# Real score products moved into the last encoder step, with twelve value groups on GpSimd and four on VectorE

### What does this kernel compute?

```python
ar = einsum('bhnd,bhmd->bhnm', qr, kr) + einsum('bhnd,bhmd->bhnm', qi, ki)
ai = einsum('bhnd,bhmd->bhnm', qi, kr) - einsum('bhnd,bhmd->bhnm', qr, ki)
mag = sqrt(ar ** 2 + ai ** 2 + 1e-08) * HD ** (-0.5)
w = softmax(mag, axis=-1)
out_r = einsum('bhnm,bhmd->bhnd', w, vr)      # "values"
out_i = einsum('bhnm,bhmd->bhnd', w, vi)
attn_r = out_r @ Wo_r.T + bo_r                # "mixing stream" n, one for each token
attn_i = out_i @ Wo_i.T + bo_i
R = einsum('bnd,ned->bne', attn_r, int_Wr) - einsum('bnd,ned->bne', attn_i, int_Wi)
I = einsum('bnd,ned->bne', attn_r, int_Wi) + einsum('bnd,ned->bne', attn_i, int_Wr)
```

### What was edited?

- The real score products of all four tiles of half 1 are made in encoder step 3 (`r_scores`), and kept in `dots_r`; beside the streams only the imaginary and mixed products are left, of 1024 elements in place of 1536 (`late_scores`). Groups 0 and 1 of a tile's late scores move one stream earlier; those of tile 0 into the last evictions of step 3.
- The weights of each tile have a place of their own (`wts`).
- GpSimd makes all four value groups of tiles 0 to 2, VectorE those of tile 3. Before it was three of each of tiles 0 to 2, and VectorE the rest.
- SyncE's queue has the value loads and stores of half 0, and all of the stream's transfers, in a new order, and the first load of attention results for the streams is issued sooner.

```diff
--- before.py
+++ after.py
@@ -72,6 +72,11 @@
 EARLY = 2 * KD + 8 * N + (KD + KX) + 3 * KD + 4
 EARLY_STEP = EARLY // 2
 EARLY_QUADS = 28
+OWN = [(3, 0), (3, 1), (3, 2), (3, 3)]
+POOL_GROUPS = [4, 4, 4, 0]
+R_AHEAD = {2: range(0, 6), 3: range(6, 8)}
 SET0_MIX, SET1_MIX = 12 * N, 16 * N + 4
...
 SET0_ALL, SET1_ALL = HALVES * SET0_MIX + 36, HALVES * SET1_MIX + 28
@@ -189,7 +194,10 @@
         raw = place("raw", [P, RING, 512], F32)
         w_hi = place("w_hi", [P, RING, 512], F32R)
         w_lo = place("w_lo", [P, RING, 512], F32R)
+        gf_at = address[0]
         gf = place("gf", [P, 2, HALF], F32)
+        dots_r = place("dots_r", [P, BT, G, N, 8], F32, gf_at)
+        wts = place("wts", [P, BT, G * N, 8], F32, gf_at + 2 * KB)
         rows = place("rows", [P, HID], F32)
...
         weights_done = sem("weights_done")
@@ -343,9 +353,22 @@
                         sp.dma_start(buffer[:, w, c, :, :], heads_of(qkv[t0 + c, w, :, bt], g))\
                             .then_inc(loaded, 16)
-            def mix_qk(n, g):
-                item_qk(2, n, g, n + BT, (qk, qk2)[g % 2], (qk_loaded, qk2_loaded)[g % 2], 2)
+            def mix_qk(tile, g):
+                if tile == 0 and g < 3:
+                    item_qk(2, 0, g, BT)
+                else:
+                    item_qk(2, tile, g, tile + BT, (qk, qk2)[g % 2], (qk_loaded, qk2_loaded)[g % 2], 2)
+            def r_qk(i):
+                if i < 3:
+                    sp.wait_ge(products, BT * (G * N) + N)
+                else:
+                    sp.wait_ge(r_products, 2 * (i - 3) + 2)
+                for w in range(2):
+                    sp.dma_start(qk[:, w, i % 3, :, :], heads_of(qkv[2, w, :, i // G], i % G))\
+                        .then_inc(r_loaded[i % 3], 16)
...
@@ -451,35 +475,44 @@
                     step_quads(c0, e, at, q)
                     at = q
-                for q, it, g in ((4, i0, 1), (5, i0, 2), (8, i0, 3), (9, i1, 0)):
+                def out_v(it, g, nit, ng):
+                    item_out(0, it, g, it * G + g)
+                    item_v(0, nit, ng)
+                def r_loads(first, last):
+                    if e == 1:
+                        for i in range(first, last):
+                            r_qk(i)
+                for q, it, g in ((4, i0, 1), (5, i0, 2), (8, i0, 3), (9, i1, 0), (13, i1, 1)):
                     quads_to(q)
                     item_qk(0, it, g, it)
-                quads_to(13)
-                item_v(0, i0, 0)
-                item_qk(0, i1, 1, i1)
+                quads_to(14)
+                out_v(i0, 0, i0, 1)
+                quads_to(15)
+                out_v(i0, 1, i0, 2)
                 quads_to(17)
-                item_out(0, i0, 0, i0 * G + 0)
-                item_v(0, i0, 1)
+                out_v(i0, 2, i0, 3)
+                quads_to(19)
+                out_v(i0, 3, i1, 0)
+                item_qk(0, i1, 2, i1)
                 quads_to(21)
-                item_qk(0, i1, 2, i1)
-                item_out(0, i0, 1, i0 * G + 1)
-                item_v(0, i0, 2)
-                quads_to(22)
                 item_qk(0, i1, 3, i1)
-                quads_to(25)
-                item_out(0, i0, 2, i0 * G + 2)
-                item_v(0, i0, 3)
+                quads_to(24)
+                r_loads(0, 3)
+                quads_to(27)
+                out_v(i1, 0, i1, 1)
+                quads_to(28)
+                r_loads(3, 5)
                 quads_to(29)
-                item_out(0, i0, 3, i0 * G + 3)
-                item_v(0, i1, 0)
+                out_v(i1, 1, i1, 2)
+                r_loads(5, 8)
                 quads_to(30)
-                for g in range(2):
-                    item_out(0, i1, g, i1 * G + g)
-                    item_v(0, i1, g + 1)
+                out_v(i1, 2, i1, 3)
+                r_loads(8, 12)
                 quads_to(31)
-                item_out(0, i1, 2, i1 * G + 2)
-                item_v(0, i1, 3)
                 item_out(0, i1, 3, i1 * G + 3)
+                r_loads(12, 16)
...
@@ -546,60 +580,76 @@
-            def mix_stream(n, values, last=False):
-                k = n * 3 + (BT * G - 3)
-                mix_qk(n, 1)
-                if values:
-                    item_v(2, n - 1, 0)
-                mix_quads(0, n, (0, 1) if values else (1,))
-                mix_qk(n, 2)
-                mix_quads(0, n, (2,), 0, 2)
-                if values:
-                    item_out(1, n - 1, 0, k)
-                    item_v(2, n - 1, 1)
+            def late_out(tile, g):
+                item_out(1, tile, g, BT * G + G * tile + g)
+            def mix_stream(n):
+                last = n == N - 1
+                mix_quads(0, n, (1,))
+                if n:
                     store_ri(0, n - 1)
-                    own_v(n - 1, n - 1, 3)
-                mix_quads(0, n, (2,), 2, 4)
-                mix_quads(0, n, (3,), 0, 1)
-                mix_qk(n, 3)
-                mix_quads(0, n, (3,), 1, 3)
-                if values:
-                    item_out(1, n - 1, 1, k + 1)
-                    item_v(2, n - 1, 2)
-                mix_quads(0, n, (3,), 3, 4)
+                mix_quads(0, n, (2,))
                 if not last:
                     mix_qk(n + 1, 0)
-                if values:
-                    item_out(1, n - 1, 2, k + 2)
-                    own_out(n - 1, n - 1, 3)
+                if n:
+                    late_out(n - 1, 1)
+                    item_v(2, n - 1, 2)
+                mix_quads(0, n, (3,))
+                if not last:
+                    mix_qk(n + 1, 1)
+                if n:
+                    late_out(n - 1, 2)
+                    item_v(2, n - 1, 3)
+                if n == 1:
+                    own_v(0)
+                    own_v(1)
+                if not last:
+                    mix_quads(0, n + 1, (0,))
+                    mix_qk(n + 1, 2)
+                else:
+                    dense_quads(0, 0, 1)
+                if n:
+                    late_out(n - 1, 3)
+                    if not last:
+                        item_v(2, n, 0)
+                if not last:
+                    mix_qk(n + 1, 3)
+                    late_out(n, 0)
+                    item_v(2, n, 1)
             mix_quads(0, 0, (0,))
+            LAST_UNITS = 16 * (STEPS - 1) * 3 * N
+            sp.wait_ge(stored[0], LAST_UNITS + 16 * 2 * N + 16)
+            sp.wait_ge(r_products, 2 * BT * G)
+            for g in range(3):
+                mix_qk(0, g)
             for b in range(BT):
                 sp.wait_ge(stored[b], 16 * STEPS * 3 * N + 16)
-            item_qk(2, 0, 0, BT)
-            mix_stream(0, False)
-            with sp.Fori(1, N - 1) as n:
-                mix_stream(n, True)
-            mix_stream(N - 1, True, True)
-            own = BT - 1
-            own_v(own, BT - 1, 0, 1, None)
-            own_v(own + 1, BT - 1, 1, 0, 1)
-            for g in range(G):
-                dense_quads(0, 2 * g, 2 * g + 2)
-                if g == 0:
-                    store_ri(0, N - 1)
-                own_out(own + g, BT - 1, g, 1 - g % 2)
-                if g + 2 < G:
-                    own_v(own + g + 2, BT - 1, g + 2, 1 - g % 2, 1)
+            item_v(2, 0, 0)
+            mix_qk(0, 3)
+            for n in range(N):
+                mix_stream(n)
+            own_out(0)
+            own_v(2)
+            dense_quads(0, 1, 2)
+            store_ri(0, N - 1)
+            own_out(1)
+            own_v(3)
+            dense_quads(0, 2, 4)
+            dense_quads(0, 4, 5)
+            own_out(2)
+            dense_quads(0, 5, 6)
+            own_out(3)
+            dense_quads(0, 6, 8)
...
             for j in range(RING):
@@ -747,9 +797,9 @@
             pool.sem_inc(sup_step, 12)
-            with pool.Fori(1, N) as n:
-                for r in range(24):
-                    value(n + (BT - 1), r // 8, r % 8, n * 3 + (BT * G - 3 + r // 8))
+            for tile in range(BT):
+                for g in range(POOL_GROUPS[tile]):
+                    values(tile + BT, g, BT * G + G * tile + g, wts[:, tile])
...
             def dense_lows(dense, q):
@@ -954,9 +1004,9 @@
                         early(q)
                     quads(3 * KH // RING, 3 * KH // RING + 1)
                 else:
-                    quads(0, 11)
+                    quads(0, 10)
                     softmax(tiles[0])
-                    quads(11, 3 * KH // RING + 1)
+                    quads(10, 3 * KH // RING + 1)
                 act.wait_ge(consts, 8)
                 prepare(ACT.Sqrt, t * 2)
@@ -1022,6 +1072,18 @@
                             use = (4, 8)[s] + 2 * w + n // 2
                             act.wait_ge(bank_free[s], t * (4 * (SET0_STEP, SET1_STEP)[s]) + (4 * use + b + 5))
                             act.dma_start(qkv[t, w, n, b], stage[:, b, :]).then_inc(stored[b], 16)
+                        if last_step and (w, n) == (2, N - 2):
```

(204 more changed lines are left out.)

2 lines of the change are left out of this document (1 added, 1 removed).

### What did one profiled run look like?

One profiled execution on the slowest core, in us unless ns is written; L12 is line 12 of the kernel. 1 busy time (PEld: TensorE's weight loads), 2 busy tenths in 40 slices (PEclk: granted clock), 3 DMA queues, 4 the chain that ended last, 5 costly groups with the idle time before them and its releaser, 6 DMA issues.

```text
span 3238.2 us, 37944 instructions
## 1 busy us (share of the span) xinstructions
PE 2931.9 (91%) x12768; PEld 2380.1 (73%) x12768; DVE 1409.2 (44%) x1602; ACT 960.0 (30%) x1550; POOL 1327.1 (41%) x1232
## 2 busy tenths in 40 slices
PE   9989999989999989999998999786856698989998
PEld 7878887878887768788777788665644577776676
DVE  0130121031021664412265622587879586755615
ACT  3253212244312224310325220221222334334224
POOL 7545426545525013444202546026655244444200
PEclk9999999999999999999999999998877899999999
DMA  8868757867756776765876765655654755554221
GB/s 268 246 188 249 228 177 246 247 201 235 238 176 225 233 222 176 234 183 184 269 218 177 233 200 175 217 178 162 210 169 149 249 185 179 190 155 142 75 84 46
DMA packets 450407, 632.98 MB, mean 195 GB/s; under 512 B 41537, under 2 KB 182849, under 8 KB 449730
## 3 DMA queue, kind: packets, MB, share of 16 engines
q1 hardware_dynamic: 340928, 433.69, 43.7%
q10 hardware_dynamic: 108290, 197.11, 18.7%
q0 software_dynamic: 1024, 0.07, 0.1%
HBM read 454.00 MB, written 176.72 MB: 195 GB/s over the span
## 4 chain that ended last, share of the span: by engine, by line
PE 59%; DVE 11%; DMA 9%; POOL 8%; issue 8%; SPq 3%; ACT 2%; ACTq 0%; POOLq 0%; DVEq 0%
PE ps L1294 19%; PE ps L1295 18%; PE ps L1296 18%; DVE prod L1641 4%; DVE dots L1645 3%; DMA raw<-enc_w 2%; DMA qk<-qkv_scratch 2%; POOL pv L703 2%; DMA w_lo<-late_lo_scratch 2%; POOL w_lo L662 1%; DMA vv<-qkv_scratch 1%; POOL pv L707 1%; POOL a_lo L662 1%; SPq L343 1%; PE ps L1319 1%
## 5 line engine op out<-in xcount | busy, mean ns | idle before, releaser
L881 ACT ACTIVATE w_hi<-raw 128x512 fp32r<-128x512 f32 x780 | 485.9, 630 | 1472.3 <-PE ps L1296 1036.1
L1294 PE MATMUL ps<-w_hi,a_hi 128*128 128x512 f32 x1568 | 623.7, 398 | 67.6 <-ACT w_hi L881 42.7
L1294 PE MATMUL ps<-a_hi,w_hi 128*128 128x512 f32 x1456 | 584.5, 401 | 65.8 <-DVE a_lo L1598 32.3
L1295 PE MATMUL ps<-w_lo,a_hi 128*128 128x512 f32 x1568 | 618.6, 395 | 0.0
L1296 PE MATMUL ps<-w_hi,a_lo 128*128 128x512 f32 x1568 | 617.9, 394 | 0.0
L703 POOL TENSOR_TENSOR pv<-sm,vv 128x512 f32<-128x512 f32 x200 | 257.2, 1286 | 779.5 <-DMA vv<-qkv_scratch 765.8
L1295 PE MATMUL ps<-a_lo,w_hi 128*128 128x512 f32 x1456 | 574.2, 394 | 0.0
L1296 PE MATMUL ps<-a_hi,w_lo 128*128 128x512 f32 x1456 | 574.0, 394 | 0.0
L662 POOL TENSOR_TENSOR w_lo<-raw,w_hi 128x512 fp32r<-128x512 f32 x312 | 406.5, 1304 | 396.9 <-ACT w_hi L881 396.1
L1294 PEld LDWEIGHTS ps<-w_hi,a_hi 128*128 128x128 f32 x1568 | 299.6, 191 | 145.0 <-issue 43.5
L1294 PEld LDWEIGHTS ps<-a_hi,w_hi 128*128 128x128 f32 x1456 | 278.2, 191 | 129.6 <-issue 43.3
(11 more groups left out here) (159 smaller groups left out, 3026.1 us busy)
## 6 DMA issues: line engine op xcount, KB each, us to landing
raw<-enc_w SPq DMA_DIRECT2D x560, 256.0 KB, 3.5
enc_lo_scratch<-w_lo SPq DMA_DIRECT2D x280, 256.0 KB, 3.6
w_lo<-enc_lo_scratch ACTq DMA_DIRECT2D x280, 256.0 KB, 3.0
qkv_scratch<-stage ACTq DMA_DIRECT2D x192, 256.0 KB, 2.4
w_lo<-late_lo_scratch ACTq DMA_DIRECT2D x184, 256.0 KB, 3.2
qk<-qkv_scratch SPq DMA_DIRECT2D x128, 256.0 KB, 5.5
raw<-xs SPq DMA_DIRECT2D x96, 256.0 KB, 3.8
late_lo_scratch<-pre_lo SPq DMA_DIRECT2D x72, 256.0 KB, 3.5
```

Of the source, the lines that this page charges most:

```text
L881: act.activation(dst, raw[:, j, 0:width], ACT.Identity).then_inc(hi_done, 1)
L1294: pe.matmul(out, lh, rh, start=start, stop=False)
L1295: pe.matmul(out, lh, rl, start=False, stop=False)
```

### How long did it take before?

| | us |
|---|---|
| median of 3 runs (range) | 3246.93 (3245.07 to 3248.66) |
| the profiled execution | 3240.02 |
| its span | 3238.2 |
| TensorE busy in the span | 2931.9 (91%) |
| VectorE busy | 1409.2 (44%) |
| GpSimd busy | 1327.1 (41%) |
| TensorE busy in 1900 to 2000 | 100.0 of 100 |
| TensorE busy in 2200 to 2500 | 199.7 of 300 |
| VectorE busy in 2200 to 2500 | 256.1 of 300 |
| GpSimd busy in 2200 to 2500 | 188.8 of 300 |

### What did the forecast say?

VectorE's scores, its value groups and the single transfer queue were taken to pace half 0's streams, with TensorE waiting. Half 1 8 us earlier, less perhaps 3 us in step 3, gave 5 us off: 3241 us, range 3205 to 3282.

### What happened to the run time?

New time over old: 1.0102, so slower.

| | before | after |
|---|---|---|
| median (range) of four runs side by side, us | 3246.00 (3244.08 to 3248.66) | 3280.06 (3275.91 to 3282.28) |
| ratio | | 1.0102 (95% interval 1.0086 to 1.0118) |
| span of the profiled execution | 3238.2 | 3274.0 |

The change makes the kernel 1.0% slower; faster by 5 us was forecast. Each trace of a kernel with several executions is of one that is 4 to 11 us shorter than the kernel's median (3240.0 us for 3246.0 before, 3275.9 for 3280.1 after), so traces are compared with traces and medians with medians. To see where the 35.8 us of span come from, the trace is cut at two events that both kernels have: the first transposes of half 0's mixing streams, and the first of half 1's. The rows are TensorE's timeline (start, duration, operation, idle time before it and what ended it), first of the kernel before, then of the changed one.

A forecast was written before the change was run, and what follows sets the result against it.

The forecast's parts named there:

- The step that failed: Encoder steps 2 and 3: extra step 3 work costs TensorE perhaps 3 us, step 2's new order nothing.
- The second term: Encoder step 2: the new order was said to cost nothing.
- The first: Encoder step 3: the extra work was said to cost TensorE perhaps 3 us, by late evictions.
- The sum of 5 us off: Whole kernel: half 1 begins 8 us earlier, less perhaps 3 us for step 3's extra work.
- the forecast of twelve groups at 33 us: Half 0's streams: GpSimd's twelve value groups, spaced about 33 us, end near 2506, 27 us later than before.
- half 1 beginning near 2573: End of half 0's streams: half 1 was to begin near 2573, 8 us earlier.
- 57 was forecast: Half 0's streams: GpSimd's first group starts near 2118, the first weights of tile 0 coming about 28 us earlier.
- 65 to 70: Tail from GpSimd's end to half 1: 65 to 70 us, about 100 before, with two VectorE groups done earlier.
- The strongest way to the other side: Half 0's streams: spacing stays 37 us, twelve groups take 48 us more, about 3285 us; slower overall had 0.37.
- What VectorE was relieved of: Half 0's streams: about 70 us of real products and three value groups of some 13 us each leave VectorE.

### Why was the prediction wrong?

**The main cause.** The changed kernel is 34 us slower because of the order of work in two in-order queues during encoder steps 2 and 3. In the traces the steps became 55.7 us longer, against 19.9 us won behind them (16.1 in half 0's streams, 3.8 later). The new places of half 0's value stores make the one transfer queue wait for GpSimd with weights behind them: it stood 33.2 us at value stores within 90 us of step 2, and TensorE had a wait of 13.0 us for weights in step 2 and one of 13.1 in step 3, where it had 2.7 and 3.2. With that order alone put into the kernel before, the time was 3263.7 us for 3241.7, and the streams started 24.5 us late. The loads of the new real score products stood behind such stores as well, and VectorE, which takes its instructions in order, kept low parts that TensorE wanted behind products that had no data: a wait of 13.75 us, and one of 6.8 for an eviction. With those loads ahead of the stores the streams of the changed kernel started 18.8 us earlier. The rest, 12.5 us (55.7 = 24.5 + 18.8 + 12.5, rounded, if the parts add up), is 5.8 us of idle time of TensorE, with an eviction held 4.85 us by the scores in front of it, and 6.7 us in which the same matmuls ran longer, both against the kernel before with half 0's new order alone. With half 0's values in their old order, the real score loads ahead of the stores, half 0's last value store behind the first late score loads, and no work taken out, the kernel took 3248.6 us, a ratio of 1.0021 (1.0007 to 1.0035) to the kernel before and not 1.0102.

A part of the steps' loss is not waiting itself but what follows it: of the 55.7 us, 43.2 are idle time of TensorE, and 12.5 are longer busy time for the same matmuls, such as those that took 0.63 us in place of 0.39 for about 4 us behind the 13.0 us wait, at a granted clock of 0.50 (1.2 GHz).

**The step that failed: "the extra work in step 3 costs TensorE perhaps 3 us, by late evictions; step 2's new order nothing".** The second term, with its like in step 3, measured 24.5 us. The first had room for some 31 us in the changed kernel (55.7 less 24.5), most of it again order and not work: with all of the orders mended the streams started 16.4 us later than in the kernel before, for both terms together. The sum of 5 us off was made of one side that came out well and one that was waved through. The figures that would have priced it were at hand: back to back, a value group took about 25 us and at least 7.7 more until the next could start, while the new order leaves one or two quads of weights, four tiles each, between two stores (a quad of the second layer is 48 matmuls; 443 matmuls fill 100 us, so about 11 us). Stores with 11 to 22 us of weights between them cannot be met by groups 33 us apart, and in step 2 of the changed kernel they were issued 30 to 33 us apart (at 1209.7, 1241.5, 1271.2 and 1304.2).

**The streams: the forecast of twelve groups at 33 us, and half 1 beginning near 2573.** The mechanism held: GpSimd paces the streams, and with half of its late work left out that stretch fell from 504.4 to 419.5 us. The sizes were near, by misses that partly cancelled. The first group started 62.3 us after the first transposes, where 57 was forecast. The spacing was 30.6 us, not 33. From GpSimd's last value (2539.2) to half 1 it was 81.6 us, not 65 to 70; in that tail VectorE stood idle 16.9 us for the values of its third group, whose load was issued behind GpSimd's last store. Together that is 504 us, where the forecast adds up to about 512. The spacing before was also put too low: 37 us counts the nine groups up to the end of the last one, and from start to start it was 38.1 (305.1 us for eight), so it fell by 7.5 us and not by 4.

**The strongest way to the other side.** The rival that the forecast named had the spacing staying at 37 us, because the queue comes late to each store, and a time of about 3285 us (3241 and its 48 make 3289). The time came close to that, 3280, but for another reason: the spacing fell to 30.6, and the lateness was in the encoder steps. That the time came near is luck and does not bear out the mechanism beside it.

**What VectorE was relieved of.** Its busy time in the 400 us from 2125 fell from 338.7 to 256.1 us, as was intended. Little of it was won: in half 0's streams TensorE's waits for VectorE's output rows went from 43.3 us to nothing, while those for weights held behind value stores rose from 34.5 us in seven pieces to 77.8 in four, up to 38.6.

**Left open.** In the kernel with all of the orders mended the streams still start 16.4 us later than before (2077.0 for 2060.6): 12.3 us more idle time of TensorE, of which 6.0 is the wait for an eviction behind late scores, and 4.0 us more busy time for the same matmuls. The rest of the idle time is spread, and was not told apart; nor was it shown whether the extra products on VectorE cost anything but by the order. A kernel with the value stores on another queue was not tried.

### What carries over to other kernels?

Before work is moved off a saturated engine, ask what else shares an in-order queue with its inputs and outputs: a store that waits for a slow engine, placed ahead of a weight load, can stall TensorE as soon as the weights already loaded run out, and a load placed behind it can stall whatever stands behind its consumer. Compare the distance between two such stores, in time of the weights between them, with the period of the engine that feeds them (here 11 to 22 us in the second layer, against 33). And price the stage that receives the work as carefully as the stage that is relieved, with the slow matmuls behind each long wait (12.5 of 55.7 us here).

### What did the runs show of the hardware?

GpSimd's value product takes 1.04 us by itself and up to 2.44 beside VectorE's score products (in encoder step 2 of the changed kernel), and the two engines fall into step. In the changed kernel's streams a score product with its reduction and one value of GpSimd (three instructions) have the same period here, 3.34 us. GpSimd's timeline, and then VectorE's:

```profile
2224.95 1.60 POOL L757 TENSOR_TENSOR pv<-pv 128x256 f32<-128x256 f32 x1
2226.64 0.47 POOL L759 TENSOR_TENSOR ao<-pv 128x128 f32<-128x128 f32 x1
2227.18 1.05 POOL L753 TENSOR_TENSOR pv<-wts,vv 128x512 f32<-128x512 f32 x1
2228.30 1.60 POOL L757 TENSOR_TENSOR pv<-pv 128x256 f32<-128x256 f32 x1
```

```profile
2227.25 2.06 DVE L1738 TENSOR_TENSOR prod<-qk 128x1024 f32<-128x1024 f32 x1
2229.34 1.22 DVE L1742 TENSOR_REDUCE dots<-prod 128x16 f32<-128x1024 f32 x1
2230.59 2.06 DVE L1738 TENSOR_TENSOR prod<-qk 128x1024 f32<-128x1024 f32 x1
```

The score product is 1.23 us where GpSimd is idle (at 2211.19) and 2.06 here, longer by 0.83; the 256-wide addition is 1.60 where it was 0.72 by itself. The reduction, with one input, keeps its 1.22. The Trainium skill, "SBUF — State Buffer", "SBUF: two separate sides", says that VectorE operations with two SBUF inputs and GpSimd's that read SBUF take one pair of ports as an exclusive lock, for the whole instruction; the trace agrees, in that the two-input product is stretched and the one-input reduction is not. So a group moved from VectorE to GpSimd should relieve VectorE by less than the group's length where both are busy; no run here measured by how much. For the outcome here this was a side matter: the spacing of the groups fell all the same.
